# Linear attention on a normalised image: later statistics of the next image, a 64-column k-v sum, one product for U, and three half units held back

**Profiler page.** The page is one execution under the profiler, slowest core; times in us unless marked ns, Lnnn a source line. Parts: engine busy times, 40 slices in busy tenths (PEclk is TensorE's granted clock), DMA queues, the critical chain, the costliest instruction groups (busy, mean ns, idle before and its releaser), DMA issues.

```text
span 2244.7 us, 62613 instructions
## 1 busy us (share of the span) xinstructions
PE 2149.9 (96%) x25932; PEld 1084.8 (48%) x25932; DVE 1668.5 (74%) x2251; ACT 1636.6 (73%) x2594; POOL 1428.2 (64%) x2069
## 2 busy tenths in 40 slices
PE   2888899999999999999999999999999999999999
PEld 1344445545545454455554455454555555554444
DVE  6899988787877868877787777778687786666610
ACT  0577777777777777777777777777777777777745
POOL 1578776666666666666666666666666666666610
PEclk9999999999999999999999999999999999999999
DMA  9233246664566646665566655666456663343335
GB/s 333 58 92 94 86 127 205 210 212 156 176 211 217 193 134 218 209 209 173 164 208 209 200 162 183 198 208 213 151 184 212 207 193 120 132 132 128 114 136 202
DMA packets 206523, 391.32 MB, mean 174 GB/s; under 512 B 20640, under 2 KB 21920, under 8 KB 206240
## 3 DMA queue, kind: packets, MB, share of 16 engines
q1 hardware_dynamic: 203520, 385.95, 53.0%
q10 hardware_dynamic: 2720, 1.38, 0.3%
HBM read 253.04 MB, written 134.22 MB: 173 GB/s over the span
## 4 chain that ended last, share of the span: by engine, by line
PE 79%; DVE 11%; ACT 3%; POOL 3%; issue 2%; DMA 1%; ACTq 1%; SPq 0%; POOLq 0%; DVEq 0%
PE prod L709 15%; PE prod L711 15%; PE prod L710 15%; PE blend L744 10%; PE blend L745 9%; PE blend L746 9%; PE acc L727 6%; DVE kv L593 4%; DVE sigma L601 4%; ACT sq L444 3%; DVE stats L513 1%; DVE stats L545 1%; POOL ring L358 1%; DMA xa<-in_x 1%; POOL kv L374 1%
## 5 line engine op out<-in xcount | busy, mean ns | idle before, releaser
L593 DVE TENSOR_TENSOR kv<-prod,bias 128x960 f32<-128x960 f32 x512 | 591.6, 1156 | 290.9 <-PE acc L727 153.4
L444 ACT ACTIVATE sq<-kv 128x960 f32<-128x960 f32 x512 | 513.8, 1003 | 344.8 <-DVE kv L593 334.8
L709 PE MATMUL prod<-w_hi,ring 128*128 128x480 f16 x2048 | 750.3, 366 | 0.9 <-POOL ring L358 0.7
L710 PE MATMUL prod<-w_lo,ring 128*128 128x480 f16 x2048 | 749.6, 366 | 1.2 <-issue 1.2
L711 PE MATMUL prod<-w_hi,ring 128*128 128x480 f16 x2048 | 749.7, 366 | 1.2 <-issue 1.2
L601 DVE TENSOR_REDUCE sigma<-sq 128x64 f32<-128x960 f32 x512 | 588.1, 1149 | 150.5 <-ACT sq L444 144.0
L374 POOL TENSOR_TENSOR kv<-kv,sig_kv 128x512 f32<-128x512 f32 x512 | 542.4, 1059 | 83.6 <-DVE sig_kv L607 82.6
L358 POOL TENSOR_TENSOR ring<-xa,ring 128x512 f16<-128x512 f32 x448 | 519.4, 1159 | 0.0
L363 POOL TENSOR_TENSOR kv<-sigma,eps_h 128x64 f32<-128x64 f32 x512 | 167.1, 326 | 535.4 <-ACT sigma L450 535.4
L462 ACT ACTIVATE o_sb<-blend,shift,out_scale 128x512 f32<-128x512 f32 x480 | 366.2, 763 | 38.2 <-PE blend L746 26.6
L744 PE MATMUL blend<-ring,m_hi 128*128 128x512 f16 x1024 | 389.7, 381 | 2.8 <-DVE m_lo L624 2.8
(11 more groups left out here) (105 smaller groups left out, 1074.9 us busy)
## 6 DMA issues: line engine op xcount, KB each, us to landing
out<-o_sb SPq DMA_DIRECT2D x480, 256.0 KB, 3.4
xs<-in_x SPq DMA_DIRECT2D x448, 256.0 KB, 3.3
xa<-in_x SPq DMA_DIRECT2D x224, 512.0 KB, 4.1
ring<-in_x SPq DMA_DIRECT2D x16, 1024.0 KB, 15.0
out<-xs SPq DMA_DIRECT2D x32, 256.0 KB, 2.0
ring<-in_L_conv_w_qkv ACTq DMA_DIRECT2D x1, 768.0 KB, 16.6
ring<-in_tables ACTq DMA_DIRECT2D x1, 190.0 KB, 6.5
tab<-in_tables ACTq DMA_DIRECT2D x1, 128.0 KB, 3.4
```

The source lines that it names most:

```text
L444: nc.scalar.activation(sq[:, :].rearrange("p (t h j) -> p t h j", t=GT, j=J), kv[:, s % KVS, :, :, 0:J], ACT.Square).then_inc(squared, 1)
L593: dve.tensor_tensor(kv[:, s % KVS, :, :, 0:J], prod[:, 2 * (s % 2):2 * (s % 2) + 2, 0:KV].rearrange("p t (h j) -> p t h j", j=J), bias[:, ...
L709: pe.matmul(o, hi, w_hi[:, a, :], start=a == 0, stop=False)
L710: pe.matmul(o, hi, w_lo[:, a, :], start=False, stop=False)
```

**Starting point.**

| what | before |
|---|---|
| median of 3 runs | 2246.17 us (2246.07 to 2246.84) |
| the profiled execution's own time | 2246.39 us |
| its span in the trace | 2244.7 us |
| mean granted TensorE clock | 0.998 |
| PE busy | 2149.9 us (96%) |
| DVE / ACT / POOL busy | 1668.5 / 1636.6 / 1428.2 us |
| bias add, sum of squares on DVE, mean of one | 1156 ns, 1149 ns |
| squares, evacuation on ACT, mean of one | 1003 ns, 763 ns |
| store of 256 KB, issue to landing: from o_sb / from xs (xs takes outputs in the last image only) | 3.4 us / 2.0 us |

**Task.**

```python
B, C, H, W = 8, 256, 128, 128           # 8 images, 256 channels, 16384 tokens each; fp32
HEADS = 16                              # 16 channels per head
xn  = group_norm(x, G=32)               # mean and variance over 8 channels x 16384 tokens
qkv = einsum('bchw,oc->bhwo', xn, w_qkv) + b_qkv
q, k, v = split(qkv.reshape(b, n, HEADS, 48), 3, axis=-1)
k = layernorm(k) * kln_w + kln_b        # over the 16 channels of a head, ddof=1
v = layernorm(v) * vln_w + vln_b
kv  = einsum('bnhd,bnhe->bhde', k, v) / n       # 16x16 per head, summed over all tokens
out = einsum('bnhd,bhde->bnhe', q, kv)
return x + out
```

**Patch.** The chunks of statistics of the next image are spread over steps 5 to 52 of an image (before: 0 to 52; for the first image the spread stays). The k-v sums of the two channel halves lie in 64 columns of `acc` and are widened by a broadcast in `read_sums`; the bias column of U comes out of the same matmul as U, and is copied with it. The diagonal of M is added behind `out_shift` at the end of step 2, and no longer inside `split_m` in step 3. The half units that would be mixed in the last three projecting steps are mixed, evacuated and stored in the step after them, ahead of that step's own.

```diff
+HELD = 3
+STATS_FROM = 5
+        u_out = [small[:, 0:C + 1], acc[:, 2 * PACK:2 * PACK + C + 1]]
+        shift_out = acc[:, 512 - HALVES:512]
+        def mixes(s):
+            if not SHIFT <= s < STEPS + SHIFT or STEPS - HELD <= s < STEPS:
+                return []
+            return range(s - SHIFT - (HELD if s == STEPS else 0), s - SHIFT + 1)
-        def chunks(j):
-            n = 2 * IUNITS
-            return range(n * min(j, STATS_OVER) // STATS_OVER, n * min(j + 1, STATS_OVER) // STATS_OVER)
+        def chunks(b, j):
+            n, first = 2 * IUNITS, STATS_FROM if b else 0
+            due = [n * (min(max(i, first), STATS_OVER) - first) // (STATS_OVER - first) for i in (j, j + 1)]
+            return range(due[0], due[1])
...
# SP:  "if s >= SHIFT: store(s - SHIFT)"            -> "for k in mixes(s): store(k)"
# ACT: "if w + 1 >= SHIFT: evacuate(w + 1 - SHIFT)" -> "for k in mixes(w + 1): evacuate(k)"
# PE:  "if s >= SHIFT: mix(s - SHIFT)"              -> "for k in mixes(s): mix(k)"
...
             def copy_u(b):
-                nc.scalar.activation(u_mat[:, :, 0:C], small[:, :].rearrange(...), ACT.Copy)
-                nc.scalar.activation(u_mat[:, :, C:C + 1], acc[:, 2 * P:2 * P + 2].rearrange(...), ACT.Copy)
+                for g in range(2):
+                    nc.scalar.activation(u_mat[:, g, :], u_out[g], ACT.Copy).then_inc(u_ready, 1)
...
             def read_sums(b):
-                dve.tensor_tensor(s_mat[:, :, :], acc[:, 0:2 * P].rearrange("p (g c) -> p g c", g=2),
-                                  mask[:, None, :].to_broadcast([P, 2, P]), ALU.mult)
+                wide = [P, 2, P // PACK, PACK]
+                dve.tensor_tensor(s_mat[...], acc[:, 0:2 * PACK].rearrange(...)[:, :, None, :].to_broadcast(wide),
+                                  mask.rearrange(...)[:, None, :, :].to_broadcast(wide), ALU.mult)
-            def split_m(b):
+            def add_diagonal(b):
                 dve.wait_ge(m_prod, b + 1)
                 for g in range(2):
                     part = small[:, g * (C + P):g * (C + P) + P]
                     own(dve.scalar_tensor_tensor(part, ident[:, :], d_row[:, g:g + 1], part, ALU.mult, ALU.add))
+            def split_m(b):
                 if b >= 1:
                     dve.wait_ge(mixed, ISTEPS * b)
...
                 if j == 2 and b >= 1:
                     out_shift(b - 1)
+                    add_diagonal(b - 1)
...
-                                ins = pe.matmul(acc[r:r + PACK, g * P + r:g * P + r + PACK],
+                                ins = pe.matmul(acc[r:r + PACK, g * PACK:(g + 1) * PACK],
...
             def multiply_u(b):
-                for g in range(2):
-                    pe.matmul(small[:, g * C:(g + 1) * C], s_mat[:, g, :], g_mat[:, g, 0:C], ...)
-                for g in range(2):
-                    ins = pe.matmul(acc[:, 2 * P + g:2 * P + g + 1], s_mat[:, g, :], g_mat[:, g, C:C + 1], ...)
+                for g in range(2):
+                    ins = pe.matmul(u_out[g], s_mat[:, g, :], g_mat[:, g, :], ...)
```

More of the change, by code:

```diff
@@ L302, in _ @@
                 if b + 1 < B:
-                    for c in chunks(j):
+                    for c in chunks(b, j):
                         if b > 0 or c >= XSS:
                             load_chunk(b + 1, c)
-                if s >= SHIFT:
-                    store(s - SHIFT)
+                for k in mixes(s):
+                    store(k)
             for k in range(STEPS - OUTS - XSS, STEPS):
@@ L487, in _ @@
                     squares(w)
-                if w + 1 >= SHIFT:
-                    evacuate(w + 1 - SHIFT)
+                for k in mixes(w + 1):
+                    evacuate(k)
                 if w + 3 < STEPS:
@@ L610, in read_sums @@
                 dve.wait_ge(kv_done, batches(ISTEPS * (b + 1)))
-                dve.tensor_tensor(s_mat[:, :, :], acc[:, 0:2 * P].rearrange("p (g c) -> p g c", g=2),
-                                  mask[:, None, :].to_broadcast([P, 2, P]), ALU.mult).then_inc(s_ready, 1)
-            def split_m(b):
+                wide = [P, 2, P // PACK, PACK]
+                dve.tensor_tensor(s_mat[:, :, :].rearrange("p g (k c) -> p g k c", c=PACK),
+                                  acc[:, 0:2 * PACK].rearrange("p (g c) -> p g c", g=2)[:, :, None, :].to_broadcast(wide),
+                                  mask.rearrange("p (k c) -> p k c", c=PACK)[:, None, :, :].to_broadcast(wide),
+                                  ALU.mult).then_inc(s_ready, 1)
+            def add_diagonal(b):
                 dve.wait_ge(m_prod, b + 1)
@@ L628, in out_shift @@
                 dve.wait_ge(shift_prod, b + 1)
-                own(dve.tensor_tensor(shift[:, i, :], acc[:, 2 * P + 2:2 * P + 4], total[:, i, :], ALU.mult))
+                own(dve.tensor_tensor(shift[:, i, :], shift_out, total[:, i, :], ALU.mult))
                 dve.tensor_tensor(shift[:, i, :], shift[:, i, :], gmean[:, i, :], ALU.add).then_inc(shift_ready, 1)
@@ L758, in multiply_u @@
                 for g in range(2):
-                    pe.matmul(small[:, g * C:(g + 1) * C], s_mat[:, g, :], g_mat[:, g, 0:C], start=True, stop=True)
-                for g in range(2):
-                    ins = pe.matmul(acc[:, 2 * P + g:2 * P + g + 1], s_mat[:, g, :], g_mat[:, g, C:C + 1],
-                                    start=True, stop=True, skip_group_check=True)
+                    ins = pe.matmul(u_out[g], s_mat[:, g, :], g_mat[:, g, :], start=True, stop=True,
+                                    skip_group_check=True)
                 ins.then_inc(u_prod, 1)
@@ L775, in multiply_shift @@
                 for g in range(2):
-                    ins = pe.matmul(acc[:, 2 * P + 2 + g:2 * P + 3 + g], l_sc[:, g, :], u_mat[:, g, C:C + 1],
+                    ins = pe.matmul(shift_out[:, g:g + 1], l_sc[:, g, :], u_mat[:, g, C:C + 1],
                                     start=True, stop=True, skip_group_check=True)
@@ L791, in _ @@
                 b, j = s // ISTEPS, s % ISTEPS
-                if s >= SHIFT:
-                    mix(s - SHIFT)
+                for k in mixes(s):
+                    mix(k)
                 if b + 1 < B and j == MEAN:
```

**Effect.** About level: a run takes 0.32% less time than it did.

| what | after |
|---|---|
| median of 9 runs | 2238.16 us (2237.21 to 2242.61); 9 runs of the kernel before: 2246.33 us |
| ratio to the kernel before | 0.9968, 95% interval 0.996 to 0.9977 |
| the profiled execution's own time / its span | 2238.16 us / 2236.4 us |
| mean granted TensorE clock | 0.999 |
| PE busy | 2145.6 us, 4.3 us less |

A forecast was written before the change was run, and what follows sets the result against it. The prediction took PE as the limit after the first image; 2246.2 - 6 (step 3 wait) - 2.9 (U) + 3.6 (folding) + 1.5 (tail) = 2242.4 us. It predicted 2242.0 us, 2237.0 to 2246.0 us 8 times in 10.

The forecast's parts named there:

- 14 short waits for scaled v: PE, from 360 to 2135 us: waits only 7.6 us, each wait at most 1.0 us, read as two an image.
- the longer one: Wait of about 0.9 us an image, where step 3 loads DVE with the diagonal, the split and a chunk.
- 0.9 us of wait a boundary: Step 3's long wait was to go at seven boundaries, about -6 us.
- the slack that it counted on: Step 3: 0.66 us of diagonal and a 0.68 us chunk leave DVE, together exceeding the long wait of about 0.9 us.
- U's product: Two one-column products on PE, 0.36 us an image, absorbed by U's matmuls: eight times, -2.9 us.
- the folding: Steps 10 to 12: a second chunk in step 10 adds 0.6 us to the wait of six images, +3.6 us.
- The tail: End of kernel: last bias add about 2 us earlier, but four evacuations and held stores delay last roots and sums, about +1.5 us.
- the two terms: Gains forecast for the long wait at seven boundaries, about -6 us, and U's one-column products, -2.9 us.
- the likeliest outcome, within 0.2%: Whole kernel: chance 0.52 of within 0.2%, against 0.43 of faster and 0.05 of slower by over 0.2%.

**Why the prediction was right in direction and too small.**

**What bounds the kernel.** The prediction (2242.0 us, with 2237.0 to 2246.0 us as its range) said that PE is the limit and is held up only by 14 short waits for scaled v, two an image, the longer one set by DVE in step 3. This held. The main cause of the measured 0.32% is that VectorE has 1.34 us less to do in step 3 of an image: with the 0.66 us diagonal and the 0.68 us chunk put back there, and all else as changed, the ratio to the kernel before was 0.9999 instead of 0.9968, and PE again waited 14 times for 8.3 us in all (3.4 us in 5 waits with the change). The traces show where: steps 0 to 6 of the second to eighth image, the seven boundaries, timed from bias add to bias add, take 9.37 us less with the change, and with the two pieces put back they lost 6.83 us of that again. The chain: while those pieces stood there, the bias add of step 4 came 5.02 us after that of step 3 instead of 3.69 us; the reciprocal of step 3 follows it, then the scaling of v, and the sums of steps 0 to 3 on PE wait for that, 0.95 us an image in the third to seventh. With the change these waits are gone.

**The size of it.** The prediction counted 0.9 us of wait a boundary, about 6 us; the traces have 6.8 us. It took the waits to vanish because the two pieces exceed them. Put back one at a time, the diagonal cost 2.81 us over the seven boundaries and the chunk 2.61 us, about 0.4 us an image where the pieces take 0.66 and 0.68 us, so the slack that it counted on is there, but smaller than it assumed.

**U's product.** The prediction priced the one-column products at 0.36 us an image, 2.9 us in all. With U made by four products again, the seven boundaries lost 2.28 us, and in the tail U takes 0.87 us with the change instead of 1.20 us. The term was about right. The kernel with the four products alone put back took 2243.12 us, 4.0 us above the changed kernel by the ratios; in its trace the part beyond U's own time is 2.4 us of idle PE in a few single steps between 15 and 53, and 2.1 us in the tail, where the granted clock fell.

**The step that failed: the folding.** The prediction said that the second chunk in step 10 lengthens the folding's wait by 0.6 us in six images, +3.6 us. Nothing of this came: from the bias add of step 6 to that of step 15 the changed kernel takes 0.27 us less in sum, step 10 takes 4.99 us with two chunks where it took 5.22 us with one, and the wait for scaled v behind it, in step 12, is 0.11 us in the third to seventh image instead of 0.33 us. To add the whole chunk was to take the folding's operations for fixed work. The first of them stands at 1.04 us in the trace before, with two elements a partition to work on; it was mostly a wait for GpSimd, and the second chunk runs in that wait: the operation then takes 0.22 us. With the statistics spread from step 0 again, and one chunk in step 10, it took 1.04 us again and the step 5.23 us.

**The tail.** The prediction said +1.5 us: the last bias add gains about 2 us, but four evacuations and a store stand ahead of the last roots. The delays were right: against the bias add of step 508, the fourth last, the last bias add came 1.3 us earlier and the last roots 1.7 us later, and with them the last sums. Yet the tail took only 0.2 us more. What the prediction left out is the granted clock: it had read the 3.53 us in which PE idles only as time to be filled. Before, the last sums ran at 0.50 of the full clock and took 1.9 us; in the changed kernel's trace they run at 1.00 in 1.3 us, and the two half units behind them win another 0.5 us. With no half unit held back the kernel took 2237.38 us, the same within the intervals: in its trace the last sums start 1.35 us earlier and the last image's mixing 0.16 us later. The Trainium skill, "TensorE: Matmul & The Clock Gate", in "What's actually happening", gives an idle state of 1.2 GHz and a busy state of 2.4 GHz; the traces agree with 0.50 and 1.00. That the changed kernel's tail came out at 0.2 us is in part luck. Three other kernels with the same three half units held had the clock fall to 0.50 behind a first idle stretch of 1.98 us, as long as the changed kernel's, and their tails took 1.5 to 2.3 us more than before, which is about the term predicted.

**The sum.** -6, -2.9, +3.6 and +1.5 us gave 2242.4 us. With 0 for the folding and 0 for the tail the same terms give 2237.3 us; 2238.16 us was measured. That these agree within 0.9 us is partly chance, since the boundaries as a whole gave 0.5 us more than the two terms, the folding 0.3 us, and single steps between 15 and 53 took 1.7 us. The range of 2237 to 2246 us holds the time, but its middle was too high, and the likeliest outcome, within 0.2%, wasn't what came.

**What stays open.** Between steps 15 and 53 the traces of these kernels differ from the kernel before by -0.05 to +4.10 us over seven images. The traces show where: PE stands idle inside single projections, 0.3 to 2.3 us each, at places that differ between the kernels with four products for U and those with one. An instruction packet landed 1.0 to 1.6 us before PE went on each time; that PE waited for its own instructions is not shown. Why the clock fell in some tails and not in others is open too. Both blur every comparison of times here by a few us; the steps near a boundary repeat within 0.1 us in most images.

**What to carry to other kernels.**

In a kernel bound by one engine, look for the few steps in which another engine's list is longest, and move pieces from there to where that engine idles: 1.34 us moved out of one step in 64 was worth 0.3% of the time. A tiny instruction with a long duration in the profile is a wait in disguise; work put ahead of it can be free. When an idle stretch of TensorE is to be filled by delayed work, look at what the delayed work's follow-ups (evacuations, output buffers) stand in front of, and read the granted clock behind the stretch as well as its length, in more than one execution: here the same delayed work kept the clock up in two traces and not in three.

**What the runs showed of the hardware.**

The first folding operation on DVE has two elements a partition. Before, with one chunk ahead of it, POOL and DVE in the timeline:

```profile
1397.77 0.63 DVE L545 BATCH_NORM_STATS2 stats<-xs 128x6 f32<-128x512 f32 x1
1398.30 1.06 POOL L374 TENSOR_TENSOR kv<-kv,sig_kv 128x512 f32<-128x512 f32 x1
1398.33 1.04 DVE L571 SCALAR_TENSOR_TENSOR total<-x_scale,row_scale 128x2 f32<-128x2 f32 x1
1399.40 0.17 DVE L573 RECIPROCAL inv_total<-total 128x2 f32<-128x2 f32 x1
```

After, with two chunks:

```profile
1392.07 1.22 DVE L557 BATCH_NORM_STATS2 stats<-xs 128x6 f32<-128x512 f32 x2
1392.36 1.06 POOL L388 TENSOR_TENSOR kv<-kv,sig_kv 128x512 f32<-128x512 f32 x1
1393.21 0.22 DVE L583 SCALAR_TENSOR_TENSOR total<-x_scale,row_scale 128x2 f32<-128x2 f32 x1
```

Both times it ends within 0.02 us of the end of POOL's instruction (1399.36 and 1399.37; 1393.42 and 1393.43). It starts right behind POOL's in the first case and late in it in the second, and its duration is what is left. The chunks run beside the same POOL instruction at their usual 0.6 us. In the kernels with one chunk in step 10 its median is 1.04 us, in those with two about 0.22 us.

The Trainium skill says in "SBUF — State Buffer", under "SBUF: two separate sides", that a VectorE operation with two SBUF inputs and a GpSimd operation that reads SBUF lock the same port pair for a whole instruction, and that the later one blocks. The traces agree: this operation reads two SBUF tensors and took up to 1.06 us; the chunk reads one and takes its usual time. No run gave the operation other operands, so the ports as the reason rest on the skill and on these times.

The granted clock fell to 0.50 late in a stretch of 3.5 us in which PE did nothing, or just behind it, in the kernel before and again in both kernels with nothing held. With the stretch broken by held half units into 1.98 us and 1.7 to 2.1 us, it stayed at 1.00 in two traces and fell to 0.50 behind the first part in three; in one trace it fell to 0.50 behind 2.34 us of idle PE in the middle of the run. A shorter idle stretch did not ensure the clock.
